# A three-layer graph network kernel: both mean layers written out without register loops, the degree taken from the aggregate product

## Chip, cores and metric

The kernel runs on one core of one Trainium2 chip. The metric is the device time of one execution in microseconds, as the median of the timed runs. Beside it stands one profiled execution, with a trace of every instruction on the engines: PE is TensorE, DVE is VectorE, ACT is ScalarE, POOL is GpSimd and SP is SyncE, which here only issues transfers.

## What is computed

There are 50000 nodes with 256 features each and 25000 edges. The first stage makes a message for each edge and a gated layer from it. Then two mean layers follow, and these are what is changed:

```python
def _gnn_layer(x, row, col, W, b, g, beta):
    n = x.shape[0]
    neigh = x[col]
    agg = jax.ops.segment_sum(neigh, row, num_segments=n)
    deg = jax.ops.segment_sum(jnp.ones((row.shape[0],), x.dtype), row, num_segments=n)
    deg = jnp.maximum(deg, 1.0)[:, None]
    h = (x + agg / deg) @ W.T + b
    mu = jnp.mean(h, axis=-1, keepdims=True)
    var = jnp.mean(jnp.square(h - mu), axis=-1, keepdims=True)
    hn = (h - mu) * jax.lax.rsqrt(var + EPS) * g + beta
    return jax.nn.silu(hn)
...
x = _gnn_layer(x, row, col, W0, b0, g0, beta0)
x = _gnn_layer(x, row, col, W1, b1, g1, beta1)
```

Here `row` is the source and `col` the destination of each edge. All data and all large products are float32.

## The kernel before

`program` runs phases one after the other, with a barrier of all engines between them: `load_and_prepare`, `messages`, `read_slots`, `crowded_tiles` "A", `gated_block`, and then for each mean layer a `crowded_tiles` and a `mean_block`. The first mean layer is called "B" and the second "C"; the names of their tiles begin with `B_` and `C_`.

`mean_block` works on 196 pairs of tiles (K is 196; a pair is 256 nodes, two to a partition; the last pair is shorter). For pair k:

- SP loads the nodes' own rows into `hb` (256 KB, `load`), in C also the rows for the residual into `xb` (`load_residual`), and stores `y` in B or `res` in C (`store`).
- POOL copies the two columns of row numbers of this pair from the table `row_of` into `rows_now` (`copy_rows`), runs a small multiplication on `tick` (`anchor_on_pool`, L80), and issues two indirect transfers, one for each j, that gather up to 128 neighbour rows each into `nb` (`gather`, L1397).
- DVE makes two one-hot matrices `hot` by comparing `iota` with a column of `lane_of` (`one_hot`, L1499).
- PE multiplies `hot` by `nb` (`aggregate`, L1418). In B alone it also multiplies the high halves of `hot`, read as bfloat16, by a column of ones: two products of one column whose results in `deg_ps` are the nodes' degrees (L1416). A float32 product shows in the trace as two weight loads and two matmuls.
- DVE raises the degree to at least one (`degree`), inverts it into `rdeg` (`invert_degree`; C uses the `rdeg` that B left), and forms `hm` = aggregate * `rdeg` + `hb` (`mean`, L1523).
- PE transposes `hm` (`turn`, L1428), ACT copies it out as `ht`, and PE multiplies by the weights (`layer`, L1439 the bias and L1441 the weights).
- DVE multiplies by the gain (`by_gain`, L1533), ACT sums the squares (`square`), takes the root once in three pairs (`root`), DVE inverts it (`invert`) and applies it (`scale`, L1553), ACT takes the silu (`silu`, L1486), and in C DVE adds the residual (`residual`, L1563).

Each engine walks through its bodies by `run_steps`: at step s it calls each body for pair s - lag. PE's lags are 1 for `aggregate`, 3 for `turn` and 5 for `layer`; DVE's order within a step is `by_gain`, `degree` or `residual`, `one_hot`, `invert`, `invert_degree`, `mean`, `scale`. The first 16 to 22 steps and the last ones are written out; those between them are a hardware loop over a register, with six pairs in its body, so that indices are computed from the register. `hb`, `nb`, `u`, `y`, `xb` and `res` are rings of six buffers, `hot`, `hm`, `ht`, `v` and the PSUM tiles have two each. A gather into `nb` waits until the aggregate product of six pairs earlier is done; `load` waits for `hm` of six pairs earlier.

Inside the loop the gathers read their row numbers from `rows_now`, not from `row_of`. `nb` is cleared in front of its first six gathers, one buffer ahead of each (L1393), since gathers leave out the lanes that have no edge.

## Time and profile before

| what | value |
|---|---|
| time, median of 3 runs | 3285.78 us (3284.54 to 3285.98) |
| span of the profiled execution, first to last instruction | 3281.0 us |
| instructions in it | 74224 |
| busy: PE, DVE, ACT, POOL | 88%, 79%, 73%, 69% |
| mean granted TensorE clock | 0.944 |
| layer B, from its first instructions to the start of C's phases | about 1820 to 2520 us |
| layer C | about 2530 to 3281 us |

How to read the rows: times are us from the start of the span. A row of the timeline has its start, the time covered, engine, line, operation, output<-inputs and a count; equal instructions in a row are merged, and an interval behind a mark such as [0.30 <-issue] is the idle time before it and what ended it. "issue" is idle time in which the engine waited for nothing that the profile shows. An instruction's duration includes the part in which the next one has already begun, so the time from one start to the next is what it costs in a row of instructions. PE's durations are modelled.

### The profile page before, as it was taken

Reading aid. Unit: us, or ns where it says so; the run is one execution under the profiler, and the core shown is the slowest. Engines: PE = TensorE matmul, PEld = TensorE weight load, DVE = VectorE, ACT = ScalarE, POOL = GpSimd, SP = SyncE. Lnnn points to the kernel's source line nnn. Section 1 sums busy time; section 2 is a strip of 40 time slices with the busy share of each in tenths; the row PEclk is TensorE's granted clock in tenths of the full one; section 3 lists DMA queues with packets and bytes.
Section 4 is the critical chain, followed back from the end, with each engine's and each line's share of the span. In section 5 each row is a group of like instructions: output and inputs, shape, how many; then the busy total and the mean of one; then the engine's idle time right before and its main releaser. Section 6 shows DMA issues by size and latency. Waiting matters only on the chain. (4 is left out here: it accounts for less than half of the span.)

```text
span 3281.0 us, 74224 instructions
## 1 busy us (share of the span) xinstructions
PE 2882.6 (88%) x15684; PEld 2288.5 (70%) x15684; DVE 2596.0 (79%) x9105; ACT 2379.8 (73%) x5401; POOL 2254.3 (69%) x3396
## 2 busy tenths in 40 slices
PE   3767666499999999999998699999996899999997
PEld 1333333288888888888887588888885777777775
DVE  4767777578888888888887488888886788889888
ACT  1434444378888888888888388888886677777777
POOL 4777777576666666666663577777774777777774
PEclk9777877699999999999999799999998999999999
DMA  3222222334444444454444366666664688888886
GB/s 89 78 84 95 92 90 90 111 118 159 158 159 162 160 158 158 158 163 160 157 157 137 117 191 193 192 192 191 192 191 134 207 251 250 250 249 255 252 247 203
DMA packets 315743, 545.49 MB, mean 166 GB/s; under 512 B 80575, under 2 KB 83560, under 8 KB 315523
## 3 DMA queue, kind: packets, MB, share of 16 engines
q1 hardware_dynamic: 233696, 438.90, 40.9%
q0 software_dynamic: 78400, 103.22, 11.7%
q10 hardware_dynamic: 3554, 2.45, 0.3%
q14 instruction: 73, 0.60, 0.1%
q8 instruction: 20, 0.33, 0.0%
HBM read 389.78 MB, written 231.70 MB: 189 GB/s over the span
## 5 line engine op out<-in xcount | busy, mean ns | idle before, releaser
L1397 POOL DMA_INDIRECT C_nb<-rows,C_rows_now x392 | 429.1, 1095 | 145.9 <-issue 138.6
L1037 POOL DMA_INDIRECT mb<-rows,rows_now x392 | 407.5, 1040 | 175.9 <-issue 175.0
L1397 POOL DMA_INDIRECT B_nb<-rows,B_rows_now x392 | 401.8, 1025 | 157.7 <-issue 157.4
L1441 PE MATMUL bank<-wt_sb,C_ht 128*128 128x256 f32 x1568 | 395.6, 382 | 0.0
L1078 PE MATMUL bank<-w_sb,ht 128*128 128x256 f32 x1568 | 394.6, 381 | 0.0
L1441 PE MATMUL bank<-wt_sb,B_ht 128*128 128x256 f32 x1568 | 392.8, 380 | 0.0
L1098 PE MATMUL bank<-w_sb,r 128*128 128x256 f32 x1568 | 371.1, 380 | 3.0 <-ACT r L1159 3.0
L1098 PEld LDWEIGHTS bank<-w_sb,r 128*128 128x128 f32 x1568 | 283.0, 190 | 33.9 <-ACT r L1159 3.5
L1441 PEld LDWEIGHTS bank<-wt_sb,C_ht 128*128 128x128 f32 x1568 | 269.3, 192 | 46.3 <-issue 0.6
L1078 PEld LDWEIGHTS bank<-w_sb,ht 128*128 128x128 f32 x1568 | 268.4, 191 | 45.9 <-issue 0.3
L1441 PEld LDWEIGHTS bank<-wt_sb,B_ht 128*128 128x128 f32 x1568 | 267.3, 190 | 45.5
L1418 PE MATMUL bank<-C_nb,C_hot 128*128 128x256 f32 x784 | 213.0, 395 | 80.9 <-DMA C_nb<-rows,C_rows_now 55.8
L1135 ACT ACTIVATE z<-bank,nm,rs 128x256 f32<-128x256 f32 x392 | 200.2, 561 | 106.7 <-DVE nm L1243 106.2
L1066 PE MATMUL bank<-hotA,mb 128*128 128x128 f32 x1568 | 272.7, 276 | 0.0
L1476 ACT ACTIVATE C_ht<-bank 128x512 f32<-128x512 f32 x196 | 117.1, 597 | 194.4 <-PE bank L1441 167.6
L516 POOL DMA_INDIRECT xg<-in_x_dram,row_now x196 | 203.7, 1039 | 73.8 <-issue 73.4
L1043 POOL DMA_INDIRECT slots_src<-entry_nowA,place_nowA x196 | 201.3, 1027 | 76.7 <-issue 58.1
L1066 PEld LDWEIGHTS bank<-hotA,mb 128*128 128x128 f32 x1568 | 238.1, 192 | 5.0
L498 POOL DMA_INDIRECT slots_dst<-entry_now_dst,place_now_dst x196 | 202.4, 1033 | 53.5 <-issue 53.2
L1418 PEld LDWEIGHTS bank<-C_nb,C_hot 128*128 128x128 f32 x784 | 139.8, 191 | 139.1 <-issue 109.1
L569 PE MATMUL bank<-hot_dst,rest 128*128 128x392 bf16 x196 | 83.9, 428 | 173.5 <-DVE picked_dst L650 173.5
L1476 ACT ACTIVATE B_ht<-bank 128x512 f32<-128x512 f32 x196 | 117.1, 598 | 161.0 <-PE bank L1441 115.3
(211 smaller groups left out, 8260.0 us busy)
## 6 DMA issues: line engine op xcount, KB each, us to landing
xb<-in_x_dram SPq DMA_DIRECT2D x195, 256.0 KB
x_rows<-x1b SPq DMA_DIRECT2D x195, 256.0 KB
rows<-h2b SPq DMA_DIRECT2D x195, 256.0 KB
B_hb<-rows SPq DMA_DIRECT2D x195, 256.0 KB
rows<-B_y SPq DMA_DIRECT2D x195, 256.0 KB
C_hb<-rows SPq DMA_DIRECT2D x195, 256.0 KB
C_xb<-x_rows SPq DMA_DIRECT2D x195, 256.0 KB, 3.6
out_dram<-C_res SPq DMA_DIRECT2D x195, 256.0 KB
```

What stands on the lines that cost most here:

```text
L498: pool.indirect_dma_start(out=slots, out_offset=bass.IndirectOffsetOnAxis(ap=place_now[c % 2][:, u:u + 1], axis=0), in_=entry_now[c % 2][: ...
L516: pool.indirect_dma_start(out=xg[c % 6][:, u, :], out_offset=None, in_=x, in_offset=bass.IndirectOffsetOnAxis(ap=row_now[c % 6][:, u:u + 1 ...
L1037: pool.indirect_dma_start(out=mb[c % 8][:, j, :], out_offset=None, in_=msg_rows, in_offset=bass.IndirectOffsetOnAxis(ap=rows_now[c % 8][:, ...
L1043: pool.indirect_dma_start(out=slots, out_offset=bass.IndirectOffsetOnAxis(ap=place_now[c % 4][:, 0:1], axis=0), in_=entry_now[c % 4][:, :] ...
L1066: last = pe.matmul(to, mb[c % 8][:, j, f * P:(f + 1) * P], hot[c % 2][:, j, :], start=False, stop=True)
L1078: last = pe.matmul(part, ht[c % 2][:, f, j, :], w_sb["w1"][:, f, :], start=False, stop=(f == 1))
L1098: last = pe.matmul(o_ps[c % 2][:, j * D:(j + 1) * D], r[c % 2][:, f, j, :], w_sb["w2"][:, f, :], start=False, stop=True, skip_group_check= ...
L1135: last = act.activation(to[:, j * D:(j + 1) * D], of[:, j * D:(j + 1) * D], func, bias=nm[s % 2][:, m:m + 1], scale=rs[s % 2][:, m:m + 1])
L1397: pool.indirect_dma_start(out=nb[c % 6][:, j, :], out_offset=None, in_=table, in_offset=bass.IndirectOffsetOnAxis(ap=rows_now[c % 6][:, j: ...
L1418: last = pe.matmul(agg_ps[c % 2][:, j * D:(j + 1) * D], hot[c % 2][:, j, :], nb[c % 6][:, j, :], start=True, stop=True)
L1441: last = pe.matmul(part, ht[c % 2][:, f, j, :], w[:, f, :], start=False, stop=(f == 1))
L1476: act.activation(ht[c % 2][:, :, :, :].rearrange("p f j n -> p (f j n)"), ht_ps[c % 2][:, :], ACT.Copy).then_inc(ht_ready, 1)
```

## The change

- `mean_block` is called for B and C as before, but each engine walks through its steps by a new function `in_order`, which writes out all 196 pairs; no register loop is left in it. The other phases keep their loops.
- The gathers read their row numbers straight from `row_of`; `rows_now`, its copy, `tick` and the multiplication on it are gone.
- `nb` has 258 columns for each j instead of 256, the last two set to 1.0 by DVE once POOL has cleared all six buffers; POOL waits for that before its first gather. In B `aggregate` runs over 257 columns, and the 257th result is the degree. The two degree products and the wait for `deg_raised` ahead of them are gone from PE.
- PSUM is one tensor of eight banks. An aggregate takes two banks (one for each j) instead of one, `ht` and `z` one each, `deg_ps` none.
- `one_hot` is one `tensor_tensor` over 2x128 columns with both inputs broadcast, instead of two `tensor_scalar` of 128.
- ACT waits once for `ss_set` at the start. Ring sizes, lags, the order within a step and all other waits stay.

```diff
+def in_order(count, stages):
+
+    deepest = max(lag for lag, _ in stages)
+    for s in range(count + deepest):
+        for lag, body in stages:
+            if 0 <= s - lag < count:
+                body(s - lag)
...
-        banks = [whole.enter_context(nc.psum_tensor(f"bank{n}", [P, 512], F32)) for n in range(8)]
+        psum = whole.enter_context(nc.psum_tensor("psum", [P, 8, 512], F32))
+        banks = [psum[:, n, :] for n in range(8)]
...
 def mean_block(nc, name, N, K, TAIL, iota, ident, ones16, eps, w, bias, g_wide, b_wide, lane_of, row_of, rdeg,
-               own_rows, table, residual_rows, result, banks):
-
-
-
-
-    U = 6
+               own_rows, table, residual_rows, result, psum):
+
     last_layer = residual_rows is not None
+    R, G = 6, 3
+    WIDE = D if last_layer else D + 1
...
-        hb = ring("hb", 6, [P, 512])
-        nb = ring("nb", 6, [P, 2, D])
-        rows_now = ring("rows_now", 6, [P, 2], I32)
+        hb = ring("hb", R, [P, 512])
+        nb = ring("nb", R, [P, 2, D + 2])
...
-        tick = sb("tick", [P, 2])
...
-        agg_ps, ht_ps, z_ps, deg_ps = banks[0:2], banks[2:4], banks[4:6], banks[6:8]
...
+        agg_ps = [psum[:, 2 * m:2 * m + 2, :] for m in range(2)]
+        ht_ps = [psum[:, 4 + m, :] for m in range(2)]
+        z_ps = [psum[:, 6 + m, :] for m in range(2)]
...
-        rows_copied = sem("rows_copied")
+        ones_set = sem("ones_set")
...
             @block.gpsimd
             def _(pool):
-                pool.memset(tick[:, :], 0.0).then_inc(cleared, 1)
-                pool.wait_ge(cleared, 1)
-
-                def copy_rows(i, c):
-                    k = U * i + c
-                    wait(pool, nb_in[c % 6], 32 * (i + c // 6))
-                    pool.tensor_copy(rows_now[c % 6][:, :], row_of[:, bass.ds(2 * k, 2)]).then_inc(rows_copied, 1)
-
-                def gather(i, c):
-                    k = U * i + c
-                    wait(pool, agg_done, k - 5)
-                    pool.wait_ge(rows_copied, k + 1)
-                    if isinstance(k, int) and k < 6:
-                        pool.memset(nb[c][:, :, :], 0.0).then_inc(cleared, 1)
-                        pool.wait_ge(cleared, k + 2)
-                    anchor_on_pool(pool, tick)
+                for m in range(R):
+                    pool.memset(nb[m][:, :, :], 0.0).then_inc(cleared, 1)
+                pool.wait_ge(ones_set, R)
+
+                def gather(k):
+                    wait(pool, agg_done, k - R + 1)
                     for j in range(2):
                         pool.indirect_dma_start(
-                            out=nb[c % 6][:, j, :], out_offset=None, in_=table,
-                            in_offset=bass.IndirectOffsetOnAxis(ap=rows_now[c % 6][:, j:j + 1], axis=0),
-                            bounds_check=table.shape[0] - 1, oob_is_err=False).then_inc(nb_in[c % 6], 16)
-
-                run_steps(pool, K, U, [(0, copy_rows), (0, gather)])
+                            out=nb[k % R][:, j, 0:D], out_offset=None, in_=table,
+                            in_offset=bass.IndirectOffsetOnAxis(ap=row_of[:, 2 * k + j:2 * k + j + 1], axis=0),
+                            bounds_check=table.shape[0] - 1, oob_is_err=False).then_inc(nb_in[k % R], 16)
+
+                in_order(K, [(0, gather)])
 
             @block.tensor
             def _(pe):
-                def aggregate(i, c):
-                    k = U * i + c
+                def aggregate(k):
                     pe.wait_ge(hot_made, k + 1)
-                    pe.wait_ge(nb_in[c % 6], 32 * (i + c // 6 + 1))
+                    pe.wait_ge(nb_in[k % R], 32 * (k // R + 1))
                     wait(pe, hm_ready, k - 1)
-                    if not last_layer:
-                        wait(pe, deg_raised, k - 1)
-
-                        halves = hot[c % 2][:, :, :].bitcast(BF16).rearrange("p j (n w) -> p j n w", w=2)
-                        for j in range(2):
-                            pe.matmul(deg_ps[c % 2][:, 2 * j:2 * j + 1], halves[:, j, :, 1], ones16[:, 0:1], start=True, stop=True)
                     for j in range(2):
-                        last = pe.matmul(agg_ps[c % 2][:, j * D:(j + 1) * D], hot[c % 2][:, j, :], nb[c % 6][:, j, :],
+                        last = pe.matmul(agg_ps[k % 2][:, j, 0:WIDE], hot[k % 2][:, j, :], nb[k % R][:, j, 0:WIDE],
                                          start=True, stop=True)
                     last.then_inc(agg_done, 1)
...
+                act.wait_ge(ss_set, 2)
+                in_order(K, [(4, ht_out), (SC + 1, silu), (7, root), (6, square)])
 
             @block.vector
             def _(dve):
                 for m in range(2):
                     dve.memset(ss[m][:, :], 1.0).then_inc(ss_set, 1)
-
-                def one_hot(i, c):
-                    k = U * i + c
+                dve.wait_ge(cleared, R)
+                for m in range(R):
+                    dve.memset(nb[m][:, :, D:D + 2], 1.0).then_inc(ones_set, 1)
+
+                def one_hot(k):
                     wait(dve, agg_done, k - 1)
-                    for j in range(2):
-                        last = dve.tensor_scalar(hot[c % 2][:, j, :], iota[:, 0:P], lane_of[:, bass.ds(2 * k + j, 1)], None,
-                                                 ALU.is_equal)
-                    last.then_inc(hot_made, 1)
-
-                def degree(i, c):
-                    k = U * i + c
+                    dve.tensor_tensor(hot[k % 2][:, :, :], iota[:, 0:P].unsqueeze(1).to_broadcast([P, 2, P]),
+                                      lane_of[:, 2 * k:2 * k + 2].unsqueeze(2).to_broadcast([P, 2, P]),
+                                      ALU.is_equal).then_inc(hot_made, 1)
+
+                def degree(k):
                     dve.wait_ge(agg_done, k + 1)
                     wait(dve, rdeg_ready, k - 1)
-                    dve.tensor_scalar(dg[c % 2][:, :], deg_ps[c % 2][:, 0:4:2], 1.0, None, ALU.max).then_inc(deg_raised, 1)
-
-                def invert_degree(i, c):
-                    k = U * i + c
+                    dve.tensor_scalar(dg[k % 2][:, :], agg_ps[k % 2][:, :, D], 1.0, None, ALU.max).then_inc(deg_raised, 1)
+
+                def invert_degree(k):
                     dve.wait_ge(deg_raised, k + 1)
-                    dve.reciprocal(rdeg[:, bass.ds(2 * k, 2)], dg[c % 2][:, :]).then_inc(rdeg_ready, 1)
...
+                def mean(k):
                     dve.wait_ge(agg_done, k + 1)
-                    dve.wait_ge(h_in[c % 6], 16 * (i + c // 6 + 1))
+                    dve.wait_ge(h_in[k % R], 16 * (k // R + 1))
                     wait(dve, ht_done, k - 1)
                     if not last_layer:
                         dve.wait_ge(rdeg_ready, k + 1)
                     for j in range(2):
                         half = slice(j * D, (j + 1) * D)
-                        last = dve.scalar_tensor_tensor(out=hm[c % 2][:, half], in0=agg_ps[c % 2][:, half],
-                                                        scalar=rdeg[:, bass.ds(2 * k + j, 1)], in1=hb[c % 6][:, half],
+                        last = dve.scalar_tensor_tensor(out=hm[k % 2][:, half], in0=agg_ps[k % 2][:, j, 0:D],
+                                                        scalar=rdeg[:, 2 * k + j:2 * k + j + 1], in1=hb[k % R][:, half],
                                                         op0=ALU.mult, op1=ALU.add)
                     last.then_inc(hm_ready, 1)
 
...
 
                 stages = [(6, by_gain)] + ([(2, degree)] if not last_layer else [(SC + 2, residual)])
                 stages += [(0, one_hot), (8, invert)] + ([] if last_layer else [(2, invert_degree)])
-                run_steps(dve, K, U, stages + [(2, mean), (SC, scale)])
+                in_order(K, stages + [(2, mean), (SC, scale)])
```

The bodies left out differ only in that k is a plain number and c % 6, c % 2 and c // 3 are written as k % R, k % 2 and k // G.

## Rows read from the trace of the kernel before

**Rows 1.** The page's head, and the engines' shares of the chain that ended last.

```profile
span 3281.0 us, 74224 instructions
...
POOL 11%; issue 8%; PE 2%; POOLq 1%; DMA 1%; ACT 0%; DVE 0%; DVEq 0%; ACTq 0%
```

**Rows 2.** Busy us and (instructions) of PE, PEld, DVE, ACT, POOL; clock; DMA share; GB/s; B and C amid the loops.

```profile
1900.00:2400.00 500.00, 496.16 (x2928) 414.22 (x2927) 431.92 (x1365) 412.49 (x1024) 370.44 (x585) 1.00 0.63 192
2600.00:3200.00 600.00, 557.37 (x2946) 448.07 (x2943) 533.78 (x1365) 460.48 (x1148) 463.48 (x654) 1.00 0.81 251
```

**Rows 3.** Groups by line, 1900 to 2400 us (B): POOL.

```profile
L1397 POOL DMA_INDIRECT B_nb<-rows,B_rows_now x292 | 298.8, 1023 | 116.0 <-issue 116.0
...
L80 POOL TENSOR_TENSOR B_tick<-B_tick 128x1 f32<-128x1 f32 x147 | 38.0, 259 | 12.6
L1386 POOL COPY B_rows_now<-row_of_src 128x2 int32 x146 | 33.8, 232 | 0.5
```

**Rows 4.** Groups by line, 2600 to 3200 us (C): POOL's, PE's aggregate, DVE's residual.

```profile
L1397 POOL DMA_INDIRECT C_nb<-rows,C_rows_now x328 | 359.6, 1096 | 121.8 <-issue 115.8 <-PE bank L1418 2.2
...
L1418 PE MATMUL bank<-C_nb,C_hot 128*128 128x256 f32 x652 | 176.4, 393 | 42.3 <-DMA C_nb<-rows,C_rows_now 25.5 <-issue 15.4
...
L1533 DVE TENSOR_TENSOR C_u<-bank,g_wide 128x512 f32<-128x512 f32 x164 | 113.2, 690 | 66.2 <-PE bank L1441 63.7
L1563 DVE TENSOR_TENSOR C_res<-C_y,C_xb 128x512 f32<-128x512 f32 x163 | 111.4, 683 | 0.0
...
L1386 POOL COPY C_rows_now<-row_of_src 128x2 int32 x163 | 52.8, 324 | 0.7
L80 POOL TENSOR_TENSOR C_tick<-C_tick 128x1 f32<-128x1 f32 x163 | 51.7, 317 | 14.0
```

**Rows 5.** Timeline of POOL in B: the two gathers of one pair.

```profile
2202.11 1.05 POOL L1397 DMA_INDIRECT B_nb<-rows,B_rows_now  x1 [0.53 <-issue]
2203.46 1.00 POOL L1397 DMA_INDIRECT B_nb<-rows,B_rows_now  x1 [0.30 <-issue]
```

**Rows 6.** Timeline of PE in B, from one pair's aggregate to the next.

```profile
2199.71 1.11 PE L1418 MATMUL bank<-B_nb,B_hot 128*128 128x256 f32 x4
...
2203.05 0.19 PE L1416 MATMUL bank<-ones,B_hot 128*128 128x1 bf16 x2
2203.10 1.11 PE L1418 MATMUL bank<-B_nb,B_hot 128*128 128x256 f32 x4
2204.05 0.60 PE L1428 MATMUL bank<-ident,B_hm 128*128 128x128 f32 x4
```

**Rows 7.** Timeline of PE early in C, before the residual has begun.

```profile
2559.65 1.03 PE L1418 MATMUL bank<-C_nb,C_hot 128*128 128x256 f32 x4
2560.52 0.60 PE L1428 MATMUL bank<-ident,C_hm 128*128 128x128 f32 x4
...
2562.90 1.03 PE L1418 MATMUL bank<-C_nb,C_hot 128*128 128x256 f32 x4
```

**Rows 8.** Timeline of DVE in C, one step.

```profile
2902.68 0.69 DVE L1533 TENSOR_TENSOR C_u<-bank,g_wide 128x512 f32<-128x512 f32 x1 [0.16 <-PE bank L1441]
2903.29 0.68 DVE L1563 TENSOR_TENSOR C_res<-C_y,C_xb 128x512 f32<-128x512 f32 x1
2903.89 0.48 DVE L1499 TENSOR_SCALAR C_hot<-iota,lane_of_src 128x128 f32<-128x128 f32 x2
2904.29 0.87 DVE L1523 SCALAR_TENSOR_TENSOR C_hm<-bank,rdeg,C_hb 128x256 f32<-128x256 f32 x2
2905.07 0.87 DVE L1553 SCALAR_TENSOR_TENSOR C_v<-C_u,C_rs,beta_wide 128x256 f32<-128x256 f32 x2
```

**Rows 9.** Columns as in Rows 2, a busy stretch of C.

```profile
2740.00:2760.00 20.00, 19.34 (x107) 16.26 (x106) 19.88 (x52) 17.09 (x46) 15.50 (x23) 1.00 0.87 273
```

**Rows 10.** Timeline of POOL at the start of B.

```profile
1820.92 0.10 POOL L1380 MEMSET B_tick<- 128x2 f32 x1 [1.60 <-POOLq L74]
...
1821.41 0.56 POOL L1393 MEMSET B_nb<- 128x512 f32 x1
...
1822.86 1.08 POOL L1397 DMA_INDIRECT B_nb<-rows,B_rows_now  x1 [0.61 <-issue]
```

**Rows 11.** Columns as in Rows 2: B in code written out, before its loops.

```profile
1860.00:1900.00 40.00, 38.61 (x226) 31.36 (x224) 31.71 (x104) 30.14 (x75) 29.81 (x47) 1.00 0.56 171
```

**Rows 12.** DMA queues, 1820 to 1900 us: instruction packets, MB, share of 16 engines.

```profile
q8 instruction: 3, 0.05, 0.3%
```

More of the change, by code:

```diff
@@ L1340, in mean_block, with rows_of, lanes_of, closes_group @@
         if last_layer:
-            x_in = [sem(f"x_in{m}") for m in range(6)]
+            x_in = [sem(f"x_in{m}") for m in range(R)]
             res_ready = sem("res_ready")
+        def rows_of(rows, k):
+            return pair_rows(rows, k) if k < K - 1 else last_rows(rows, k, TAIL)
+        def lanes_of(k):
+            return P if k < K - 1 else TAIL
+        def closes_group(k):
+            return k % G == G - 1 or k == K - 1
         with nc.Block() as block:
@@ L1362, in store, with load, load_residual @@
-                def store(i, c):
-                    k = U * i + c
-                    full = not (isinstance(k, int) and k == K - 1)
-                    lanes = P if full else TAIL
+                def load(k):
+                    wait(sp, hm_ready, k - R + 1)
+                    sp.dma_start(hb[k % R][0:lanes_of(k), :], rows_of(own_rows, k)).then_inc(h_in[k % R], 16)
+                def load_residual(k):
+                    wait(sp, res_ready, k - R + 1)
+                    sp.dma_start(xb[k % R][0:lanes_of(k), :], rows_of(residual_rows, k)).then_inc(x_in[k % R], 16)
@@ L1437, in layer @@
                     for j in range(2):
-                        part = z_ps[c % 2][:, j * D:(j + 1) * D]
+                        part = z_ps[k % 2][:, j * D:(j + 1) * D]
                         pe.matmul(part, ones16[:, :], bias[:, :], start=True, stop=False)
                         for f in range(2):
-                            last = pe.matmul(part, ht[c % 2][:, f, j, :], w[:, f, :], start=False, stop=(f == 1))
+                            last = pe.matmul(part, ht[k % 2][:, f, j, :], w[:, f, :], start=False, stop=(f == 1))
@@ L1535, in invert @@
-                def invert(i, c):
-                    k = U * i + c
-                    if c % 3 != 2 and not (isinstance(k, int) and k == K - 1):
+                    dve.tensor_tensor(u[k % R][:, :], z_ps[k % 2][:, :], g_wide[:, :], ALU.mult).then_inc(u_ready, 1)
+                def invert(k):
+                    if not closes_group(k):
                         return
-                    group = (U // 3) * i + c // 3
-                    wait(dve, v_ready, 3 * (group - 1))
+                    group = k // G
+                    wait(dve, v_ready, G * (group - 1))
```

128 lines of the change are left out of this document (51 added, 77 removed).

## The prediction

> **What bounds the kernel now.** The chain that ended last comes first: POOL holds 11% of the span, PE 2%, every other engine less [rows 1]. The reader is to see which engine paces the stage at the end, although the page's busy shares put PE on top. Then the busy times in the two steady stretches. In C PE ran 2946 instructions in 600 us, and a pair takes 18 (4 aggregate, 4 transposes, 2 bias, 8 weight products), so 164 pairs passed, 3.66 us each; in B it is 2928 by 20 (the two degree products more), 146 pairs at 3.42 us [rows 2].
>
> Does POOL explain both? Its groups by line, per pair: in B two gathers of 1.023, the copy 0.232, the small product 0.259, idle 116.0/146 = 0.79 and 12.6/147 = 0.09, together 3.42 us [rows 3]. In C two of 1.096, then 0.324 and 0.317, idle 0.74 and 0.09, together 3.66 us [rows 4]. Both sums meet the pace, and its idle time is nearly all "issue": POOL has no slack. It is the bound in both layers.
>
> PE comes right behind. In B it goes from one aggregate to the next in 2203.10 - 2199.71 = 3.39 us without a wait [rows 6], so POOL at 3.42 leads by 0.03. In C, where data lies ready, it takes 2562.90 - 2559.65 = 3.25 us [rows 7]. DVE in C: the starts of its five parts span 2.39 us from `by_gain` to `scale`; `scale` costs about as much as `mean`, 0.78, so a step is 3.17, plus a third of a small reciprocal, 3.2 us [rows 8]. The transfers hold 0.81 of the 16 engines in C, or 0.81 x 3.66 = 2.97 us a pair, and 0.63 in B, or 2.15 us [rows 2].
>
> **POOL's copy and product go.** Left are two gathers and the gap between them, 0.30 us as between the two of one pair [rows 5]: 2 x (1.023 + 0.30) = 2.65 us in B, 2 x (1.096 + 0.30) = 2.79 in C. If the longer gap of 0.53 that now stands ahead of a pair's first gather [rows 5] stays, it is 0.23 more, 3.02 in C. Either end is below PE's 3.25, so POOL leaves the path, and how exactly it is paid does not enter the sum. It then runs ahead until the ring of six `nb` is full, and the landing of a gather, for which PE waited 25.5 us in C [rows 4], has five pairs, 5 x 3.25 = 16 us, of cover. If that cover were gone, those waits would come back, 25.5/163 = 0.16 us a pair.
>
> **Degree products and the 257th column.** B's PE step is 3.39, C's 3.25, with the same work otherwise; the difference 0.14 us is the degree pair itself (0.05 from its start to the aggregate's) and the longer first product behind it (0.95 from aggregate to transpose in B, 0.87 in C) [rows 6, 7]. It goes. The new column adds one to 256 in four matmuls; the four take 0.87 us [rows 7], so 0.003 us by proportion. No row has an odd count. Bounds: nothing, or at most the 0.14 that the degrees cost now. I take 0.01. B's PE step: 3.26 us.
>
> **One-hot by one instruction.** Now 2904.29 - 2903.89 = 0.40 us for two; a `tensor_tensor` of 512 columns, `residual`, costs 0.60 [rows 8]. Half of it is 0.30, with its fixed part whole at most 0.60; nearer to half, 0.33. DVE's step in C falls from 3.2 to 3.1 and stays under PE's 3.25. At 0.60 it would be 3.4 and DVE the bound. In B DVE is busy 432/146 = 2.95 us a pair [rows 2] and has room for either.
>
> The Trainium skill has a rule against this edit (SBUF — State Buffer, Who interferes with whom): a DVE instruction with two SBUF inputs contends with a GpSimd one that reads SBUF, and the later one waits for the whole of the other. Here the rows speak otherwise: `residual` has two SBUF inputs and took 683 ns, `by_gain` of the same size with one input from PSUM 690 [rows 4], though gathers ran 60% of the time. By the rule the new one-hot would meet a gather with chance 0.6 and wait half of 1.1 us, 0.33 us a pair; the sum goes by the row.
>
> **Written out.** No loop, no computed index; DVE, ACT and SP have nothing on the path to give. The cost could be in fetching instructions. The stretch of B that is written out already, 1860 to 1900 us, ran 226 PE instructions in 40 us, 3.54 us a pair against 3.42 in the loop [rows 11]; so between nothing and 0.12 us a pair, 47 us for 392 pairs. PE was busy 38.6 of those 40 us, and part of the excess will be the filling of the pipeline. I take nothing, and keep 47 for the range. The Trainium skill (Runtime: NRT & Kernel Launch, Instruction fetch mechanics) holds that straight code is prefetched with most of the cost hidden, and a taken branch is what breaks this; by it too the term is nothing, and no row of a loop's edge shows a gain.
>
> **Start of a block.** POOL's work begins at 1820.92 and its first gather at 1822.86, 1.9 us later, behind one memset of about half a microsecond [rows 10]. With six (some 3.1 us), the hand-over to DVE and back for its six small ones (about 1 us: the 0.61 ahead of the first gather [rows 10] and as much again halved) it is 4.1. So 2 us later in each block, 4 in all. The memsets ahead of later gathers go, but PE's ramp was already counted at the mean pace; left at nothing.
>
> **The pipeline behind.** Late next is PE. `hot`, `hm` and `ht` have one PE step of lead and finish well inside it. SP's loads wait for `hm` and `res_ready` as before and only come at a closer pace. C's transfers need 2.97 of 3.25 us: a share of 0.91. A stretch of 20 us ran at 0.87 and 273 GB/s with PE, DVE near full [rows 9]; 0.91 means 251 x 3.66 / 3.25 = 283 GB/s [rows 2], beyond any row shown. I give C 0.06 us a pair for it: 3.31.
>
> **Sum.** B: 195 x (3.42 - 3.26) = 31 us. C: 195 x (3.66 - 3.31) = 68 us. Starts -4. Together 95 us from the profiled execution: span 3281.0 to 3186. The median lies 4.8 above the span, 3285.8, so the predicted time is 3191 us. Its own range: C at PE's bare 3.25 and nothing lost at the starts gives 16 less, 3175; C at 3.40, 18 more, 3209.
>
> **The rivals.**
> - Transfers (or DVE) hold C above PE. For: the share of 0.91, which no stretch shows, and DVE's 3.1 with a one-hot of unknown price. Against: 0.87 was reached with nothing waiting on loads. C at 3.47: 195 x 0.16 = 31 more, 3222 us; between 3209 and 3240.
> - C gains nothing, since transfers were the limit all along and POOL's pace only follows them. For: 0.81 and gathers 7% longer than B's. Against: POOL's sum is its own time and gap, not waiting. 68 more: 3259 us.
> - One-hot and gathers block each other (the rule above), 0.33 us on DVE's 3.1 in C: 3.43 or so, 23 more, 3214 us.
> - The change does not do what it says: fetches in straight code cost what the stretch written out lost, 0.12 a pair: 47 more, 3238 us.
> - Slower than before: fetches stall PE. Its place is each 16 KB block of PE's code. In the first 80 us of B, some 22 pairs, three such packets came, taking 0.3% of 16 engines x 80 us, 1.3 us each [rows 12]; so one per 7.3 pairs, 54 for both layers. Wholly exposed once, that is 70 us, 3261. The gain of 95 is gone from 1.8 us per block; at two such waits per block, 2.6 us, it is 140, 3331 us. Against: the stretch with three of them lost at most 0.12 us a pair, 0.9 per block [rows 11].
>
> **How the numbers follow.** The forecast has 0.58; transfers or DVE 0.20; C unchanged 0.05; blocking 0.06; fetches at 0.12 a pair 0.07; slower 0.04. 3191 is the likeliest. The range goes from 3173 (a little below the bare floor) to 3240: it leaves out C unchanged, slower, and edges, about 0.13. All cases but the last are faster; 0.2% (6.6 us) is about what a measurement here tells from no change. Faster 0.94, within 0.02, slower 0.04.
>
> **What would show it.** PE's aggregates 3.25 to 3.27 us apart in B, evenly, and 3.25 to 3.4 in C; POOL with waits for the aggregate (the ring full) where it had only "issue"; the degree's line gone; the one-hot near 0.33 us; the DMA share in C near 0.9; the first gather 4 us after its block's start. Wrong would be: PE waiting for transfers or for DVE in C at most pairs, gathers longer than 1.1 us, idle time put down to "issue" on PE at even distances of six or seven pairs, or aggregates of 257 columns much above 0.22 us a matmul.

## The result and the profile after

The changed kernel takes 3170.14 us (median of 4 runs, 3167.9 to 3174.8) against 3285.88 us for the kernel before (4 runs, 3284.54 to 3287.0): a ratio of 0.965, with a 95% interval of 0.9636 to 0.9664. The forecast was 3191 us in a range of 3173 to 3240, so the time lies 3 us below the range: the direction and the engine that sets the pace came out as forecast, and the gain of 116 us is 21 us more than the sum gave.

The page's head, the chain that ended last and the instruction queue of the changed kernel, which answer to [rows 1, 12]:

```profile
span 3167.3 us, 65003 instructions
...
q8 instruction: 72, 1.18, 0.2%
...
PE 20%; issue 0%; ACT 0%; DVE 0%; POOL 0%; DMA 0%; DVEq 0%; POOLq 0%; ACTq 0%
```

POOL has left the chain and PE stands in it alone, with no "issue" beside it. Amid B, over the stretch of [rows 2], and amid C, over the first 500 us of the one there (columns as there):

```profile
1900.00:2400.00 500.00, 500.00 (x2768) 428.08 (x2767) 437.81 (x1284) 425.12 (x1074) 309.53 (x307) 1.00 0.66 203
...
2600.00:3100.00 500.00, 500.00 (x2771) 428.61 (x2770) 495.12 (x1130) 425.66 (x1079) 406.17 (x308) 1.00 0.89 284
```

PE is busy for all of both. A pair now takes 18 of its instructions in B too: 2768/18 = 153.8 pairs in 500 us and 2771/18 = 153.9, that is 3.25 us each, against 3.42 and 3.66. C does it with transfers at a share of 0.89 and 284 GB/s. POOL's groups by line, B and then C, answer to [rows 3, 4]:

```profile
L1392 POOL DMA_INDIRECT B_nb<-rows,row_of_src x307 | 309.5, 1008 | 190.5 <-PE psum L1406 142.3 <-issue 48.2
```

```profile
L1392 POOL DMA_INDIRECT C_nb<-rows,row_of_src x308 | 406.6, 1320 | 93.9 <-issue 80.8 <-PE psum L1406 13.1
```

In B POOL waits for PE's aggregates, since its ring is full. In C it hardly does, and its gathers take 1.32 us instead of 1.10: 2 x (1.320 + 0.305) = 3.25 us, exactly PE's pace. So the sum of POOL's own time meets the pace again in C, and that alone no longer tells which engine sets it. A second number does: how many pairs POOL is ahead when an aggregate starts. Counted in the traces at six aggregates from pair 30 to 185 (gathers that have ended, by two, less the pairs before this one), it was 1.5 to 2 pairs in C of the kernel before, where POOL was the bound; it is 5.5 in B now, the ring full, and 4.0 at each of the six in C. What settles it is the kernel with two compares below: there C's gathers take 1.09 us, and the pace is 3.25 all the same. PE's timeline in C, two aggregates and what lies between, and then DVE's, answer to [rows 7, 8]:

```profile
2802.24 1.03 PE L1406 MATMUL psum<-C_nb,C_hot 128*128 128x256 f32 x4
2803.11 0.60 PE L1415 MATMUL psum<-ident,C_hm 128*128 128x128 f32 x4
...
2805.49 1.03 PE L1406 MATMUL psum<-C_nb,C_hot 128*128 128x256 f32 x4
```

```profile
2802.51 0.69 DVE L1513 TENSOR_TENSOR C_u<-psum,g_wide 128x512 f32<-128x512 f32 x1
2803.12 0.68 DVE L1540 TENSOR_TENSOR C_res<-C_y,C_xb 128x512 f32<-128x512 f32 x1
2803.72 0.42 DVE L1483 TENSOR_TENSOR C_hot<-iota,lane_of_src 128x256 f32<-128x256 f32 x1
2804.05 0.87 DVE L1504 SCALAR_TENSOR_TENSOR C_hm<-psum,rdeg,C_hb 128x256 f32<-128x256 f32 x2
```

The distance of the aggregates is 2805.49 - 2802.24 = 3.25 us, which it was before only where data lay ready. The one-hot costs 2804.05 - 2803.72 = 0.33 us, as forecast, and no idle time shows between DVE's parts here. How far DVE stands behind PE can't be read from that, since an instruction's duration goes on when the next could already begin; the kernels without bias show it.

The whole layers are read from the line of the aggregates: first and last start of its products, in the kernel before and then in the changed one.

```profile
L1418 PE MATMUL bank<-B_nb,B_hot x784: 379/379/776, 1829.5 to 2498.7; 128*128 128x256 f32 x196
...
L1418 PE MATMUL bank<-C_nb,C_hot x784: 379/379/767, 2538.3 to 3251.6; 128*128 128x256 f32 x196
```

```profile
L1406 PE MATMUL psum<-B_nb,B_hot x784: 377/380/767, 1832.3 to 2466.2; 128*128 128x257 f32 x196
...
L1406 PE MATMUL psum<-C_nb,C_hot x784: 379/379/766, 2505.5 to 3137.6; 128*128 128x256 f32 x196
```

B went from 669.2 to 633.9 us, 35.3 less; C from 713.3 to 632.1, 81.2 less; 116.5 in all. The spans differ by 3281.0 - 3167.3 = 113.7, since block B began 3 us later (1824.15 against 1820.92), behind phases whose work the change doesn't touch.

The start of B, POOL's timeline, answers to [rows 10]:

```profile
1824.15 2.85 POOL L1386 MEMSET B_nb<- 128x516 f32 x6 [1.61 <-POOLq L83]
1828.12 1.08 POOL L1392 DMA_INDIRECT B_nb<-rows,row_of_src  x1 [1.11 <-DVE B_nb L1479]
```

The first gather starts 4.0 us after the block's start, as forecast (4.1). But the first aggregate, at 1832.3, is 8.15 us after it, where it was 1829.5 - 1820.9 = 8.6 before. Up to the first aggregate nothing was paid; the pairs behind it are looked at with the last experiments.

### The profile page after: what moved, and what is told of

Its sections match the earlier page's. It is cut to its first block and busy times, and to the rows that moved or that the text cites. A ratio compares the mean times of both kernels' runs of the same rounds, so it can differ in the third digit from the quotient of the medians.

```text
span 3167.3 us, 65003 instructions
## 1 busy us (share of the span) xinstructions
PE 2824.3 (89%) x15292; PEld 2284.7 (72%) x15292; DVE 2567.6 (81%) x8725; ACT 2361.6 (75%) x5401; POOL 2107.3 (67%) x2610
## 3 DMA queue, kind: packets, MB, share of 16 engines
q14 instruction: 148, 1.21, 0.1%
## 5 line engine op out<-in xcount | busy, mean ns | idle before, releaser
L1392 POOL DMA_INDIRECT C_nb<-rows,row_of_src x392 | 506.1, 1291 | 120.3 <-issue 102.8
L1392 POOL DMA_INDIRECT B_nb<-rows,row_of_src x392 | 395.4, 1009 | 227.8 <-PE psum L1406 159.5
L1088 PE MATMUL psum<-w_sb,ht 128*128 128x256 f32 x1568 | 394.6, 381 | 0.0
L1427 PE MATMUL psum<-wt_sb,B_ht 128*128 128x256 f32 x1568 | 392.8, 380 | 0.0
L1427 PE MATMUL psum<-wt_sb,C_ht 128*128 128x256 f32 x1568 | 392.8, 380 | 0.0
L1108 PE MATMUL psum<-w_sb,r 128*128 128x256 f32 x1568 | 371.1, 380 | 3.0 <-ACT r L1169 3.0
L1108 PEld LDWEIGHTS psum<-w_sb,r 128*128 128x128 f32 x1568 | 283.0, 190 | 33.9 <-ACT r L1169 3.5
L1088 PEld LDWEIGHTS psum<-w_sb,ht 128*128 128x128 f32 x1568 | 268.4, 191 | 45.9 <-issue 0.3
L1427 PEld LDWEIGHTS psum<-wt_sb,B_ht 128*128 128x128 f32 x1568 | 267.3, 190 | 45.4
L1076 PE MATMUL psum<-hotA,mb 128*128 128x128 f32 x1568 | 272.5, 276 | 0.0
```

The source lines that it names most:

```text
L1076: last = pe.matmul(to, mb[c % 8][:, j, f * P:(f + 1) * P], hot[c % 2][:, j, :], start=False, stop=True)
L1088: last = pe.matmul(part, ht[c % 2][:, f, j, :], w_sb["w1"][:, f, :], start=False, stop=(f == 1))
L1108: last = pe.matmul(o_ps[c % 2][:, j * D:(j + 1) * D], r[c % 2][:, f, j, :], w_sb["w2"][:, f, :], start=False, stop=True, skip_group_check= ...
L1392: pool.indirect_dma_start(out=nb[k % R][:, j, 0:D], out_offset=None, in_=table, in_offset=bass.IndirectOffsetOnAxis(ap=row_of[:, 2 * k + j ...
L1427: last = pe.matmul(part, ht[k % 2][:, f, j, :], w[:, f, :], start=False, stop=(f == 1))
```

## The experiments

Each set ran beside the kernel before on its own chip, whose median differs by up to 0.3% from set to set. So the ratio to the kernel before is what compares; the paces per pair are from the profiles.

| kernel | median us | kernel before, same set | ratio (95%) | B, C us a pair |
|---|---|---|---|---|
| the changed kernel | 3170.1 | 3285.9 | 0.9650 (0.9636 to 0.9664) | 3.25, 3.25 |
| the changed kernel again | 3176.4 | 3295.0 | 0.9644 (0.9630 to 0.9657) | 3.25, 3.25 |
| copy and product back on POOL | 3331.6 | 3291.7 | 1.0126 (1.0109 to 1.0143) | 3.57, 3.75 |
| degree products back | 3200.7 | 3291.7 | 0.9724 (0.9707 to 0.9740) | 3.39, 3.25 |
| two compares | 3174.0 | 3291.7 | 0.9645 (0.9628 to 0.9661) | 3.25, 3.25 |
| loops kept, degree column alone | 3298.9 | 3291.7 | 1.0028 (1.0016 to 1.0040) | 3.47, 3.67 |
| 64 KB more a pair in C | 3173.3 | 3287.2 | 0.9649 (0.9633 to 0.9665) | 3.25, 3.25 |
| 128 KB more a pair in C | 3221.9 | 3287.2 | 0.9805 (0.9789 to 0.9822) | 3.25, 3.5 |
| C without bias | 3146.9 | 3287.2 | 0.9573 (0.9557 to 0.9589) | 3.25, 3.13 |
| C without bias, one-hot once | 3130.5 | 3287.2 | 0.9516 (0.9501 to 0.9532) | 3.25, 3.03 |
| C without bias, two compares | 3164.2 | 3295.0 | 0.9604 (0.9589 to 0.9619) | 3.25, 3.19 |
| clearing shared | 3171.9 | 3295.0 | 0.9632 (0.9618 to 0.9645) | 3.25, 3.25 |
| clearing shared, loads held | 3172.4 | 3295.0 | 0.9634 (0.9621 to 0.9647) | 3.25, 3.25 |

**The changed kernel again.** 

> The changed kernel as it is, beside the others of this set: 3170 to 3176 us, B at 3.255 and C at 3.250 us a pair.

It repeats the result at 0.9644, and is what the last set is compared with. In us it is 0.4 above what was expected, on a chip on which the kernel before takes 3295 us.

**Copy and product back on POOL.**

```diff
+                def copy_rows(k):
+                    wait(pool, nb_in[k % R], 32 * (k // R))
+                    pool.tensor_copy(rows_now[k % R][:, :], row_of[:, 2 * k:2 * k + 2]).then_inc(rows_copied, 1)
...
                     wait(pool, agg_done, k - R + 1)
+                    pool.wait_ge(rows_copied, k + 1)
+                    anchor_on_pool(pool, tick)
...
-                            in_offset=bass.IndirectOffsetOnAxis(ap=row_of[:, 2 * k + j:2 * k + j + 1], axis=0),
+                            in_offset=bass.IndirectOffsetOnAxis(ap=rows_now[k % R][:, j:j + 1], axis=0),
...
-                in_order(K, [(0, gather)])
+                in_order(K, [(0, copy_rows), (0, gather)])
```

> The changed kernel with POOL's copy of the row numbers and the small product on tick put back, still written out. Theory (POOL's own 3.42 and 3.66 us a pair paced the kernel before, the loops cost nothing): B back to 3.4 to 3.45 us a pair, C to 3.65 us or more, since gathers in C now take 1.29 us instead of 1.10; about 195 x (0.17 + 0.41) = 113 us above the changed kernel, near 3283 us. Rival (writing out the loops is what gained: indices from registers, loop edges): stays within 10 us of 3170.

It took back the whole gain and 1.3% more. POOL's groups by line in B (1950 to 2400 us):

```profile
L1403 POOL DMA_INDIRECT B_nb<-rows,B_rows_now x252 | 265.7, 1055 | 107.5 <-issue 107.5
L1396 POOL COPY B_rows_now<-row_of_src 128x2 int32<-128x2 int32 x126 | 30.7, 243 | 0.5
L89 POOL TENSOR_TENSOR B_tick<-B_tick 128x1 f32<-128x1 f32 x126 | 26.1, 207 | 19.3 <-POOL B_rows_now L1396 15.3 <-PE psum L1417 1.1
```

The same sum as in the forecast: 2 x 1.055 + 0.243 + 0.207 + 107.5/126 + 19.3/126 = 3.57 us, which is 450/126 = 3.57, the pace. So POOL's own chain sets the pace whenever it has the copy and the product, loop or no loop, and writing the loops out gained nothing of itself there. By the ratios the two instructions, with the gaps that come with them, were worth 1.0126 - 0.965 = 4.8%, or 156 us. That B is 0.15 us a pair above the kernel before (gathers 1.055 against 1.023, 0.15 against 0.09 between copy and product, more idle time ahead of gathers) was not expected and not taken apart; nor that C is at 3.75. The whole is 49 us above the 3283 that the theory gave, 6 of them this chip's.

**Degree products back.** The two products are in B alone. `WIDE` is D in both layers, an aggregate has one bank in both, as in the kernel before, and the products have another:

```diff
+                    if not last_layer:
+                        wait(pe, deg_raised, k - 1)
+                        halves = hot[k % 2][:, :, :].bitcast(BF16).rearrange("p j (n w) -> p j n w", w=2)
+                        for j in range(2):
+                            pe.matmul(deg_ps[k % 2][:, 2 * j:2 * j + 1], halves[:, j, :, 1], ones16[:, 0:1], start=True, stop=True)
```

> The changed kernel with the two degree products of B back in the place of the 257th column. Theory (PE is B's bound at 3.255 us a pair and the degree pair is worth 0.13): B at 3.387, 195 x 0.132 = 26 us more, near 3196 us. Rival (POOL's relief alone gives B its gain, the products lie in shadow): 3170 us.

B's stretch and C's:

```profile
1950.00:2400.00 450.00, 450.00 (x2658) 376.01 (x2657) 378.58 (x1108) 374.26 (x933) 267.21 (x266) 1.00 0.63 195
2650.00:3100.00 450.00, 450.00 (x2495) 385.67 (x2494) 445.41 (x1017) 382.93 (x969) 365.55 (x277) 1.00 0.89 284
```

2658/20 = 132.9 pairs in 450 us are 3.39 us each, PE busy throughout. The ratio rose by 0.0074 to 0.008, 24 to 26 us. With POOL out of the way the degree pair costs what the two PE rows differed by. The step of 3.39 us is also the one that PE had inside the register loop [rows 6], so for PE in B the loop itself cost nothing. Register loops with the copy and the product gone were not run.

**The degree column alone, loops kept.** The two degree products and their wait go as in the change, PSUM is laid out as there, and the copy, the product and the loops stay:

```diff
-        nb = ring("nb", 6, [P, 2, D])
+        nb = ring("nb", 6, [P, 2, D + 2])
...
-                        pool.memset(nb[c][:, :, :], 0.0).then_inc(cleared, 1)
+                        pool.memset(nb[c][:, :, 0:D], 0.0).then_inc(cleared, 1)
...
-                        last = pe.matmul(agg_ps[c % 2][:, j * D:(j + 1) * D], hot[c % 2][:, j, :], nb[c % 6][:, j, :],
+                        last = pe.matmul(agg_ps[c % 2][:, j, 0:WIDE], hot[c % 2][:, j, :], nb[c % 6][:, j, 0:WIDE],
```

> The kernel before, loops, copy and product kept, with the degree as the 257th column alone. Theory (POOL's 3.42 a pair paces B in the loop): at most the stalls go, 0 to 4 us less than 3286, so 3282 to 3286 us. Rival (PE paced B at 3.39): 195 x 0.13 = 26 us less, 3260 us.

It gained nothing and was 0.28% slower, 7 us above the kernel before on its chip, outside what the theory allowed. POOL in B:

```profile
L1402 POOL DMA_INDIRECT B_nb<-rows,B_rows_now x260 | 275.8, 1061 | 111.9 <-issue 111.9
L1391 POOL COPY B_rows_now<-row_of_src 128x2 int32 x130 | 25.9, 200 | 0.6
L80 POOL TENSOR_TENSOR B_tick<-B_tick 128x1 f32<-128x1 f32 x130 | 25.7, 198 | 11.2
```

POOL is still the bound: 2 x 1.061 + 0.200 + 0.198 + 0.861 + 0.086 = 3.47 us. Its gathers got longer by 0.038 us and its gaps by 0.07 a pair, and copy and product shorter by 0.09, when PE no longer ran at an even 3.39. Why was not tested.

So what a part is worth depends on which engine sets the pace: alone the column gives 7 us of loss, and once POOL is relieved 25 us of gain.

This kernel and the one with copy and product back, run in the same set, both have the degree column and POOL's copy and product. They differ in the loops, in where the buffers are cleared and in the one-hot instruction, and the one that is written out is 33 us slower (3331.6 against 3298.9). So as long as POOL was the bound, writing out and the new one-hot together lost time; which of them did was not tested.

**Two compares for the one-hot.**

```diff
-                    dve.tensor_tensor(hot[k % 2][:, :, :], iota[:, 0:P].unsqueeze(1).to_broadcast([P, 2, P]),
-                                      lane_of[:, 2 * k:2 * k + 2].unsqueeze(2).to_broadcast([P, 2, P]),
-                                      ALU.is_equal).then_inc(hot_made, 1)
+                    for j in range(2):
+                        last = dve.tensor_scalar(hot[k % 2][:, j, :], iota[:, 0:P], lane_of[:, 2 * k + j:2 * k + j + 1], None,
+                                                 ALU.is_equal)
+                    last.then_inc(hot_made, 1)
```

> The changed kernel with the one-hot as two tensor_scalar again. DVE's step in C was back to back in the changed kernel, with 0.33 us for the one-hot. Theory A (PE paces C at 3.25 and DVE has some 0.05 us of slack): two compares at 0.40 bring DVE to 3.27 or so, 0.02 x 195 = 4 us more, 3174 us. Rival (DVE is already the bound in C, or two compares hold the gathers longer): 0.07 x 195 = 14 us more or above, 3184 us.

No difference that the times can tell: 0.9645 against 0.9650, each within 0.0017, and the aggregates' distance in C is 3.25 us in both. That the median is the 3174 us that was expected is luck: the runs of this set are 0.2% longer, and the 4 us more don't show in the ratio. In C PE and DVE are both busy for the whole stretch, and POOL's gathers are short again:

```profile
2650.00:3100.00 450.00, 450.00 (x2495) 385.68 (x2494) 450.00 (x1156) 382.99 (x968) 301.98 (x278) 1.00 0.91 284
```

```profile
L1392 POOL DMA_INDIRECT C_nb<-rows,row_of_src x278 | 303.4, 1091 | 148.3 <-issue 105.7 <-PE psum L1406 42.6
```

POOL is 5.5 pairs ahead now in C too, with the ring full, and C is no faster. So the stretched gathers of the changed kernel were not what held C at 3.25 us.

**More transfers in C.** One load more a pair into a spare ring; 32 partitions are 64 KB, 64 are 128 KB:

```diff
+                def load_more(k):
+                    wait(sp, spare_in[k % R], 16 * (k // R))
+                    sp.dma_start(spare[k % R][0:32, :], last_rows(own_rows, min(k, K - 2), 32)).then_inc(spare_in[k % R], 16)
...
-                    in_order(K, [(0, load), (9, load_residual), (15, store)])
+                    in_order(K, [(0, load), (9, load_residual), (9, load_more), (15, store)])
```

> The changed kernel with one more load of 64 KB a pair in C into a buffer that nothing reads: 32 packets of 2 KB. C moves 284 GB/s at a share of 0.89 in the changed kernel, 2.89 us of transfer time in 3.25. At about 0.10 us a packet the load adds 0.2 us. Theory (transfers cost nothing until they fill the pace): 3.1 of 3.25 us, C stays at 3.25 and the time within 3 us of the changed kernel. Rival (the margin of 0.06 us that the forecast gave C at a share of 0.91 is right but begins a little later): 10 us or more above it.

> The same with 128 KB a pair: 0.42 us more, 3.31 of 3.25 us. Theory: transfers become C's bound at 3.3 to 3.4 us, 10 to 30 us above the changed kernel. Rival (packets get shorter when they are many, or the share has room that the sum by packets hides): C stays at 3.25.

C's stretch with 64 KB more, and then with 128 KB:

```profile
2650.00:3080.00 430.00, 430.00 (x2383) 368.48 (x2382) 425.58 (x972) 365.18 (x926) 349.21 (x265) 1.00 0.94 304
```

```profile
2650.00:3080.00 430.00, 405.18 (x2149) 324.46 (x2147) 385.76 (x874) 339.78 (x836) 271.35 (x241) 1.00 0.94 291
```

With 64 KB the share is 0.94 at 304 GB/s and C does not lose anything: 2383/18 = 132.4 pairs, 3.25 us. So a share of 0.91, for which the forecast gave C 0.06 us a pair, costs nothing, and the rival in which it costs 0.16 or more is out. With 128 KB C goes to 3.5 us from first to last aggregate (3.6 in the stretch shown), 49 us more than its neighbour, above the 10 to 30 expected; the share stays 0.94 while fewer bytes pass in a us. So the mean share doesn't tell the two cases apart, and the sum by packets, 3.31 us, was too low. Three of the waits over 2600 to 3100 us, with the total in us, how often, and the longest, and then the engines' shares of the chain that ended last:

```profile
DVE C_hm L1512 <- issue: 27.7, 64, 0.9
PE psum L1414 <- DVE C_hm L1512: 24.8, 48, 1.6
...
DVE C_res L1548 <- DMA out_dram<-C_res: 15.4, 23, 1.5
...
DMA 12%; DVE 4%; SPq 2%; PE 2%; issue 1%; ACT 0%; DVEq 0%; POOL 0%; POOLq 0%; ACTq 0%
```

`residual` waits for stores to land, and PE for `mean`. By the page 11% of the 12% of the chain are the loads of the nodes' own rows into `hb`, for which `mean` waits; SP as the issuer has 2%. So late landings made most of it. Whether they are late for the bytes alone or also for the order in SP's single queue was not tested.

**What stands behind PE in C.** First C's bias products are left out (C's output then lacks the bias), then its one-hot matrices are also made for two pairs only (its aggregates are then wrong), then the bias is left out with two compares:

```diff
-                    pe.wait_ge(hot_made, k + 1)
+                    pe.wait_ge(hot_made, min(k, 1) + 1 if last_layer else k + 1)
...
-                        pe.matmul(part, ones16[:, :], bias[:, :], start=True, stop=False)
+                        if not last_layer:
+                            pe.matmul(part, ones16[:, :], bias[:, :], start=True, stop=False)
...
+                    if last_layer and k > 1:
+                        return
                     wait(dve, agg_done, k - 1)
```

> The changed kernel without C's two bias products a pair, so C's output lacks the bias: PE's step in C falls by about 2 x 0.11 = 0.22 to 3.03 us. Theory (DVE and POOL stand just behind PE in C: DVE's step some 3.2, POOL 2 x (1.29 + 0.30) = 3.18): C at 3.2, 10 us or less gained of the 43 that PE gives up. Rival (they have real slack, gathers shorten): C at 3.03 to 3.1, 30 us or more gained.

> The same without bias, and C's one-hot matrices made for the first two pairs alone and used for all, so C's aggregates are wrong: DVE's step falls to about 2.87 us and holds POOL less. Theory (DVE was next behind PE): C at PE's 3.03, or at the transfers' 2.9 to 3.1; some 40 us below the changed kernel, 3130 us. Rival (transfers are next, above 3.03): C at 3.1 to 3.2, gain 10 to 30 us.

> C without its bias products, as before in this study, where C ran at 3.13 us a pair with DVE without idle time and POOL at 2 x (1.26 + 0.305) = 3.13 too; now with the one-hot as two tensor_scalar. With two compares gathers took 1.09 us instead of 1.32. Theory (DVE is what stands behind PE at 3.13, and the gathers only stretch with it): DVE's step grows by 0.06, C at 3.19, 12 us above the run without bias, 3159 us. Rival (POOL's stretched gathers were the bound): C at 3.03 to 3.10, 6 us or more below it.

C's stretches of the three, in this order:

```profile
2650.00:3080.00 430.00, 430.00 (x2198) 354.97 (x2197) 430.00 (x1008) 381.64 (x959) 346.20 (x276) 1.00 0.93 294
```

```profile
2650.00:3080.00 430.00, 430.00 (x2273) 378.74 (x2272) 409.50 (x899) 391.71 (x995) 343.45 (x285) 1.00 0.92 304
```

```profile
2650.00:3080.00 430.00, 430.00 (x2159) 348.71 (x2158) 430.00 (x1125) 377.65 (x945) 347.72 (x271) 1.00 0.92 289
```

With 16 instructions a pair these are 3.13, 3.03 and 3.19 us. Without the bias PE could do 3.03; C stops at 3.13, and gained 25 us by its ratio, between the two expectations. Taking the one-hot off DVE brings C to PE's 3.03; giving DVE 0.06 us more moves C by 0.06, as the theory had it. POOL's sum meets the pace in all three as well (2 x (1.261 + 0.305) = 3.13, 3.03 and 3.19), so it has to be told from DVE by other rows. DVE's step without the bias:

```profile
2976.90 0.67 DVE L1515 TENSOR_TENSOR C_u<-psum,g_wide 128x512 f32<-128x512 f32 x1
2977.50 0.67 DVE L1542 TENSOR_TENSOR C_res<-C_y,C_xb 128x512 f32<-128x512 f32 x1
2978.10 0.41 DVE L1485 TENSOR_TENSOR C_hot<-iota,lane_of_src 128x256 f32<-128x256 f32 x1
2978.43 0.86 DVE L1506 SCALAR_TENSOR_TENSOR C_hm<-psum,rdeg,C_hb 128x256 f32<-128x256 f32 x2
2979.22 0.86 DVE L1533 SCALAR_TENSOR_TENSOR C_v<-C_u,C_rs,beta_wide 128x256 f32<-128x256 f32 x2
2980.01 0.67 DVE L1515 TENSOR_TENSOR C_u<-psum,g_wide 128x512 f32<-128x512 f32 x1
```

Each part starts as soon as the one ahead of it allows (0.60, 0.60, 0.33, 0.79, 0.79 us), which leaves nothing of the 3.11 us; every third step has 0.07 more for `invert`, which makes 3.13. In the changed kernel 0.06 to 0.13 us a step was left over between `scale` and `by_gain`. And POOL is a steady 3.0 pairs ahead of PE here, and 3.5 with two compares, where it was 1.5 to 2 as the bound, so the rows have some 9 us to land. So DVE is next, 0.12 us behind PE, and transfers at 304 GB/s are not in the way even at 3.03.

**The start of a block.** POOL clears one buffer and gathers at once, DVE sets the ones and clears five, and PE waits once for the ones; in the second kernel SP also holds its loads from the second on:

```diff
-                for m in range(R):
-                    pool.memset(nb[m][:, :, :], 0.0).then_inc(cleared, 1)
-                pool.wait_ge(ones_set, R)
+                pool.memset(nb[0][:, :, 0:D], 0.0).then_inc(cleared, 1)
+                pool.wait_ge(cleared, 1)
...
+                    if 0 < k < R:
+                        pool.wait_ge(zeroed, k)
...
-                dve.wait_ge(cleared, R)
...
+                for m in range(1, R):
+                    dve.memset(nb[m][:, :, 0:D], 0.0).then_inc(zeroed, 1)
```

```diff
                     wait(sp, hm_ready, k - R + 1)
+                    if k == 1:
+                        sp.wait_ge(nb_in[0], 32)
```

> The changed kernel with the start of a block cut: POOL clears one nb buffer alone and starts its first gather some 1.3 us after the block's start instead of 4.0; DVE clears the other five and sets the ones. The forecast charged 2 us a block for the late first gather, and the profile shows none of it: the first aggregate came 8.2 us after the block's start, against 8.6 before. Theory A (the first gather waits behind SP's six loads of 256 KB anyway): first aggregate still some 8 us after the block's start, time within 2 us of the changed kernel. Rival (the gather's start counts): 2 x 2.7 = 5 us less, 3166 us.

> The same, and SP holds all loads of own rows but the first until the first pair's gathers have landed. Theory A: the first gather lands some 2.5 us after its issue, the first aggregate 5 to 6 us after the block's start, but the loads come later in turn; 0 to 5 us less than the changed kernel. Rival (loads are what mean waits for, and their delay costs it back): same or slower by up to 3 us.

POOL's start of B with shared clearing, and then with the loads held too, down to PE's first aggregate:

```profile
1829.45 0.53 POOL L1386 MEMSET B_nb<- 128x512 f32 x1 [1.61 <-POOLq L83]
1830.84 1.08 POOL L1394 DMA_INDIRECT B_nb<-rows,row_of_src  x1 [0.86 <-POOL B_nb L1386]
...
1837.44 5.05 PE L1408 MATMUL psum<-B_nb,B_hot 128*128 128x257 f32 x10 [31.55 <-DMA B_nb<-rows,row_of_src]
```

```profile
1828.75 10.06 SPq L1368 DMA_DIRECT2D B_hb<-rows  x7
...
1830.14 1.08 POOL L1396 DMA_INDIRECT B_nb<-rows,row_of_src  x1 [0.86 <-POOL B_nb L1388]
...
1834.77 2.05 PE L1410 MATMUL psum<-B_nb,B_hot 128*128 128x257 f32 x4 [29.91 <-DMA B_nb<-rows,row_of_src]
```

The first gather comes 1.4 us after the block's start and the first aggregate still 8.0 us after it. With the loads held it comes at 6.0. So the early gathers stood behind SP's loads, and for the first pair that hid the late start. But both kernels are 4 us faster than the changed kernel of their set (3171.9 and 3172.4 against 3176.4). For shared clearing less than 2 us was expected by theory A and 5 by the rival, so the theory was right on the first aggregate and wrong on the time. The gain lies in the pairs behind it: the 21st aggregate starts 69.9 us after the block's start in B and 69.7 in C, where it was 72.4 and 71.3 in the changed kernel of this set. So the late first gather does cost some 4 us in both blocks together, though not by the path that the forecast gave. Holding the loads gives no more: the second aggregate comes at 10.4 us, where it was 9.9. Shared clearing is the fastest version of this computation here, by 0.14%, with no overlap of the five runs of each (3170.0 to 3174.6 against 3175.3 to 3178.1; the last kernel's reach up to 3176.3).

## Why the prediction was right in kind and 21 us short

- **POOL is the bound in both layers.** Right. Its sum met the pace before and, in B, again with the two instructions put back, and 156 us hang on them.
- **"Either end is below PE's 3.25, so POOL leaves the path."** Right as to the path. But POOL's step in C was not 2.79 to 3.02 us, it was 3.25, with gathers of 1.32 us where the forecast had 1.10. The forecast named gathers longer than 1.1 us as a sign of being wrong, and POOL waiting for a full ring as a sign of being right; in C the first appeared and the second did not. It cost nothing, as the kernel with two compares shows, but the forecast had no reason that would have told so beforehand.
- **PE is next.** Right: both layers went to PE's step, 3.255 and 3.250 us from aggregate to aggregate, taken over 120 pairs.
- **The degree pair is worth 0.14, the 257th column 0.01.** Right: 0.13 by the kernel with the products back, and 0.005 for the column, the difference of B and C now.
- **One-hot at 0.33 us, DVE's step 3.1.** Right (0.33 and 3.13). The rival, one-hot and gathers blocking each other, had DVE pay, and DVE did not: `one_hot` took 421 ns in the mean in C, beside gathers that ran 81% of the time, and 416 in B. What stretched were C's gathers, so something of the kind on POOL's side is not excluded.
- **"I give C 0.06 us a pair for it: 3.31."** This is the step of the forecast that failed: a cost of transfers in C at a share of 0.91, put in without a row in which anybody waited for them. It measured nothing, 3.250 us a pair: 195 x 0.06 = 12 us of the 21. The kernel with 64 KB more shows that there was room beyond it: at a share of 0.94 no wait of PE shows. Somewhere between 64 and 128 KB more the cost begins, and then it is 0.25 us a pair and not 0.06; the share was 0.94 on either side, so it doesn't tell where.
- **"So 2 us later in each block, 4 in all."** The gather did start 2 us later. But the first aggregate did not, since SP's loads held it: 8.15 us after the block's start in place of 8.6. The sum took the whole first stretch as moved by 2 us. Shared clearing shows that a late first gather costs about 4 us against an early one, in the pairs behind the first. Against the kernel before this doesn't show as a loss: there POOL's pace held these same pairs, and the 21st aggregate came at 79.5 us in B and is at 71.7 now.
- **The pace.** I took the mean in the loops, 3.42, for the whole of B, where first to last aggregate gives 669.2 less the last pair's own products, 3.43; and I multiplied the new step by 195 although the first pairs pass faster than a step, 633.9 and 632.1 us in place of 636 and, at 3.25, 634. With the 0.005 too much for the column, which is 1 us of this, these make the remaining 5 us: 4 in B and 1 in C.
- **Fetches in straight code.** Priced at nothing, rightly. The 16 KB packets went from 20 in the kernel before to 72, and PE has no idle time in either stretch. From 1860 to 1900 us, the stretch of [rows 11], PE now ran 222 instructions in 40 us, 3.24 us a pair, busy for all of it. So the 0.12 us a pair there was not fetches; POOL's pace and the ramp are what is left, and no run takes them apart. The Trainium skill's rule (Runtime: NRT & Kernel Launch, Instruction fetch mechanics), that a straight stream is fetched ahead at little cost, agrees with the trace.
- **The range.** Its low end stood at PE's bare step with nothing lost at the starts, 3175, less 2 us. That case, which I had treated as an edge, is what happened. The 12 us for C's transfers and the 4 for the starts bring the sum only to 3175, inside the range. What put the time outside is the last 5 us, the pace read from the loops' mean: the range let the costs go to nothing, but took the gain per pair and the ramp as exact.

## What to carry to other kernels

When one engine's own chain sets the pace and the next bound is known from a stretch where data lies ready, forecast that step bare. Don't add a margin for a resource of which no row shows that somebody waits for it, but don't read its mean share as the room that is left either: here 0.94 went with no loss and with a large one. A sum of an engine's own times that meets the pace doesn't prove that this engine is the bound, since its instructions can stretch to the pace of another; look also at how far it is ahead. A late start is to be followed past the first result: here the first aggregate came no later, and the pairs behind it did. And an edit to the engine that is second in line gains nothing until the first is relieved, so parts of a change are not to be priced one by one.

## What the runs showed of the hardware

- In C the gathers' duration on POOL took 1.09, 1.21, 1.26, 1.29 or 1.32 us by kernel, against 1.01 in B, and in four of these kernels two gathers and their gaps of 0.305 came to the pace of the pair exactly. With two compares of one tensor input each it was 1.09, with one `tensor_tensor` 1.32, both at 3.25 us a pair. But with one `tensor_tensor` and the copy back on POOL it was 1.10, and without bias and with two compares 1.29. What they fit themselves to was not found. One thing shows in the traces: of the 200 gathers of pairs 75 to 174 in C of the changed kernel every one began when `scale` or `residual` was the last to have begun on DVE, and ended when `by_gain` or `mean` was; they took 1.23 and 1.41 us in turn. Over the same pairs in B, which has no `residual`, they took 1.00 and 1.01. So the lengthening goes by where a gather falls in DVE's step. The mechanism is not shown.
- The transfer engines carried 304 GB/s in C at a share of 0.94 with no wait on PE; with 128 KB more a pair in place of 64, the share stayed at 0.94, the rate fell to 291 GB/s and C's pace went from 3.25 to 3.5 us.
- A float32 product over 257 columns costs what one over 256 does, within 0.001 us a matmul (PE's step of 3.255 against 3.250 with four of them).
